# Folding Wq and Wk with the feature projection at the start of a kernel, and loading and splitting the first operands of its second stage ahead

## The chip, the cores and the metric

The kernel runs on one core of a Trainium2 chip. The metric is the device time of one execution in microseconds (us); shown is the median of several. Engines are TensorE (PE in the profile, its weight loads PEld), VectorE (DVE), ScalarE (ACT), GpSimd (POOL) and the DMA queues that SyncE (SP) and GpSimd issue into.

## The reference, cut to what matters

The input x is (8, 512, 256), eight batches of 512 tokens. It is normalised, and two branches are added to it.

```python
xn = layernorm(x)
# branch 1, linear attention: 16 heads of 64, features of 64
q, k, v = heads(xn @ Wq), heads(xn @ Wk), heads(xn @ Wv)
qf, kf = relu(q @ proj) + 1e-6, relu(k @ proj) + 1e-6      # proj is 64 x 64, the same for all heads
kv, k_sum = kf^T v, sum_n kf                               # per head
branch1 = ((qf kv) / (qf . k_sum + 1e-6)) @ Wo + bo
# branch 2: a transformer layer on xn
y = xn + softmax_attention(rmsnorm(xn, g1), wq, wk, wv, wo)   # 16 heads of 16, causal
branch2 = y + moe(rmsnorm(y, g2), gate, w1, w2, w3)           # 4 experts, top 2
out = x + branch1 + branch2
```

Since a head's features are relu(xn Wq_h proj), the kernel needs only the folded weights Wq_h proj and Wk_h proj. They are FP32 matrices of 256 x 1024. For products in the faster format (fp32r) each operand is kept as two parts: a "high" part, a cast of it, and a "low" part, the difference. A product then is three matmuls (`mm3`, L105 to L107).

## The kernel before, in words

The kernel has three stages, each a function with a block of its own; at the end of a block all engines wait for one another.

**softmax_attention** goes through the eight batches as a pipeline of four steps that are worked on at once. `program` (L666) calls `part(eng, f, m, e, t, par)` on every engine: f is the batch whose "front" is made (statistics, xr, its turn xrT, the projections, rotation, qk), m the one whose row maxima are taken, e the one whose exponentials and products with v are made, t the one in the tail (on2, o2T, wO, y2). In the first two calls, (0, None, None, None) and (1, 0, None, None), there are no exponentials; in the second TensorE does the whole front of batch 1 and then batch 0's maxima. `order` writes out, the same for every engine, in what order the pieces of a part come. The maxima go through three banks of PSUM (MAXB, from 1), a custom operation or a reduction on VectorE for each (L598, L594). In the last calls f, then m, then e are None. y2 of a batch is stored to device memory (L324).

On SP the lead-in loads ident, mask, g1, wq, wk, wv, wo (of the softmax attention), cos and sin, and then calls `load_ahead` (L2106), which loads Wq of the linear attention (1 MB) and two copies of proj into `pblk`, as a block diagonal. VectorE's `prepare_weights` (L634), called behind the statistics of batch 0 and ahead of its xr, waits for g1, cos, sin and all four weights. ScalarE zeroes the stacks qs and kp (L629, L630), the second pair after the first front's xrT casts. Batch f+1 of x is loaded by GpSimd. Projections' low parts go over VectorE (L565, L585), high parts over ScalarE (L491, L487). q and k go through device memory into stacks: SP's L319 stores, L340 to L350 load, and L329 places the negated maxima.

**linear_attention** begins with a preparation. SP loads Wk, Wv, Wo, sel, then waits for all y2 and loads y2 of batch 0 (`r1`), bo, g2 and the gate. TensorE, for Wq and then Wk, makes 16 transposes (L1732), waits for copies of them to SBUF (half by ScalarE, L1758, half by VectorE, L1805), makes 16 FP32 products with pblk (L1741, two records each), and ScalarE and VectorE make high and low parts (L1764, L1812). ScalarE casts Wv (L1761) and Wo (L1768), GpSimd makes their low parts (L1783, L1787). GpSimd loads x of batch 0 (L1617). VectorE takes its statistics (L1295), GpSimd the root (L1604), VectorE makes xn (L1309), TensorE turns it (L956), ScalarE and VectorE make xnT's parts (L1157, L1321). VectorE also zeroes hm and KV (L1820 to L1830), makes r1 = y2 + xn (L1316) with its statistics (L1426 to L1438), SEL and G. Its order is: copy of Wq's turn, hm and KV, copy of Wk's turn, split of WQ, statistics and xn, split of WK, xnT, r1 and its statistics, SEL, G.

Then `program` runs the batches. TensorE's `pe_part` makes for each of four row tiles two ring units with WK and two with WV, in two banks of PSUM in turn; unit u waits for unit u-2 to be evacuated (kf by VectorE, L1349; va by ScalarE, L1176). Also in this loop, by "units", the experts' weights are scaled, split and stored to `w_scratch`. **experts** follows, with 67 tiles of gathered rows.

Of the kernel before, what the change touches and what calls it, by code (L numbers as in the profile page):

```python
# [109 lines left out]
def softmax_attention(nc, x, g1, wq, wk, wv, wo, ident_d, mask_d, cos_d, sin_d, qk_d, y2_d, y2_stored, ident, load_ahead, zero_ahead):  # L110
# [8 lines left out]
    rows_of = (P, P, WV)  # L119

    with ExitStack() as ctx:
# [5 lines left out]

        identb = sb("identb", [P, 2, P], BF16)
# [5 lines left out]
        wA = [sb(f"wA{i}", [P, KT, WQK + WV], F32R) for i in range(2)]  # L134
# [4 lines left out]
        x_sb = sb("x_sb", [P, NJ, D])  # L139
# [7 lines left out]
        xr = sb("xr", [P, NJ, D])  # L147
        xrT = [sb(f"xrT{i}", [P, KT, S], F32R) for i in range(2)]
        rc = sb("rc", [P, NJ, WQK])
        rs = sb("rs", [P, NJ, WQK])  # L150
        qr = sb("qr", [P, NJ, WQK])
# [3 lines left out]
        qk = sb("qk", [P, 2, 3, S], F32R)  # L155
        qs = [sb(f"qs{i}", [P, NU, S], F32R) for i in range(2)]
        kp = [sb(f"kp{i}", [P, 2, NKV, S], F32R) for i in range(2)]
# [4 lines left out]
        prob = sb("prob", [P, 2, 4, 1280])  # L162
        oT = sb("oT", [P, 2, S])
# [7 lines left out]
        FRONT, MAXB, EXPB, PVB, TAILB = 0, 1, 4, 6, 7  # L171

        ident_loaded = sem("ident_loaded")
# [129 lines left out]

        def sync_part(sp, f, m, e, t, par):
            if f is not None and e is None:
# [46 lines left out]
        def pe_part(pe, f, m, e, t, par):  # L352
            for what, n, k in order(f, m, e, t):
# [35 lines left out]
                elif what == "max":  # L389
                    j, heads = MUNITS[k]  # L390
                    i = 6 * n + k
                    if i == 0 and isinstance(m, int) and m < 2:
                        pe.wait_ge(ones_loaded[par], 32)
# [21 lines left out]
                elif what == "exp":  # L415
                    i = 5 * n + k
                    if i == 0:
                        pe.wait_ge(shift_loaded, 32 * (e + 1))
# [60 lines left out]
        def act_part(act, f, m, e, t, par):  # L479
            for what, n, k in order(f, m, e, t):  # L480
# [13 lines left out]
                elif what == "exp":  # L494
                    i = 5 * n + k
                    act.wait_ge(exp_psum, NX * e + i + 1)
# [169 lines left out]
        def program(eng, part):  # L666


            part(eng, 0, None, None, None, 1)
            part(eng, 1, 0, None, None, 0)  # L670
            part(eng, 2, 1, 0, None, 1)
# [5 lines left out]
            part(eng, None, None, B - 1, B - 2, 0)  # L677
            part(eng, None, None, None, B - 1, 1)

# [3 lines left out]
        def _(sp):  # L683
# [14 lines left out]
        def _(pe):  # L698
            pe.wait_ge(ident_loaded, 16 * 2)
            program(pe, pe_part)  # L700

        @block.scalar
        def _(act):
            act.wait_ge(pool_ready, 1)
            zero_stacks(0)
            program(act, act_part)

        @block.gpsimd
        def _(pool):
# [10 lines left out]
            program(pool, pool_part)  # L720
# [7 lines left out]
def linear_attention(nc, x, wk, wv, wo, bo, sel_d, g2, gate, w1, w2, w3, route, y2_d, xf_d, w_d, out, ident, pblk, qs,  # L728
                     plan, ahead_loaded, y2_stored, z_stored, r1_stored, xf_stored, wh_stored, wl_stored, ahead):
# [15 lines left out]
    with ExitStack() as ctx:  # L745
# [5 lines left out]

        bob = sb("bob", [P, D])
        mhalf = sb("mhalf2", [P, NJ])

        WQ, WK, WV = ([sb(f"{n}{i}", [P, KT, INNER], F32R) for i in range(2)] for n in ("WQ", "WK", "WV"))

        w_at = nc.sbuf_base - 4 * WEXP
# [3 lines left out]
        xn = sb("xn", [P, NJ, D])  # L761
# [7 lines left out]
        xnT = [sb(f"xnT{i}", [P, KT, S], F32R) for i in range(2)]  # L769
# [73 lines left out]
        wk_loaded = sem("wk_loaded")  # L843
        wv_loaded = sem("wv_loaded")
        wo_loaded = sem("wo_loaded")
        turned = sem("w_turned")
        turned_copied = sem("w_turned_copied")
# [1329 lines left out]
```

## Time and profile before

| | us |
|---|---|
| median of 3 runs | 1603.94 |
| lowest, highest | 1603.54, 1605.7 |
| the profiled execution, its own time | 1612.61 |
| its span in the trace | 1610.8 |
| softmax attention, in the trace | 0 to 520 |
| linear attention | 521 to about 1112 |
| experts | about 1112 to 1611 |

| engine | busy, us | share |
|---|---|---|
| TensorE | 1484.0 | 92% |
| VectorE | 883.7 | 55% |
| ScalarE | 620.4 | 39% |
| GpSimd | 421.2 | 26% |

Mean granted clock of TensorE: 0.958 of 2.4 GHz. Times in the rows are microseconds from the start of the span, the mean duration of one instruction is in ns. A row of a timeline gives start, duration, engine, line, operation, what it writes and reads, how many instructions are merged in it, and in brackets how long the engine was idle before it and what ended that.

### The profile page before, as it was taken

What the parts mean: (1) busy time and instruction counts of PE and PEld (TensorE: products, weight loads), DVE (VectorE), ACT (ScalarE), POOL (GpSimd) and SP (SyncE); (2) the same over time, 40 slices, a digit from 0 to 9 for tenths busy, and PEclk for the clock granted to TensorE, in tenths of its full rate; (3) what the DMA queues carried; (4) which work ended last, traced back from release to release, by engine and by line L of the source; (5) the groups of instructions that cost most, each with busy time, mean ns of one, the idle gap of its engine ahead of it and who ended that gap; (6) DMA issues with size and microseconds to landing.
All of it is one profiled execution on the core that took longest, in us unless ns stands there. A gap on an engine that the chain in (4) does not pass through costs nothing. (4 is left out here: it accounts for less than half of the span.)

```text
span 1610.8 us, 27693 instructions
## 1 busy us (share of the span) xinstructions
PE 1484.0 (92%) x10088; PEld 1188.9 (74%) x10088; DVE 883.7 (55%) x2204; ACT 620.4 (39%) x1272; POOL 421.2 (26%) x331
## 2 busy tenths in 40 slices
PE   3899999999997799999999999966999999999997
PEld 2666676666655678787886888856888888888886
DVE  5878778778741656646546456484333333333332
ACT  4044554554554333424324232220333334333333
POOL 3011011001000324335334252211333333333332
PEclk8689999999998799999999999978999999999999
DMA  4625534632601543434334322133922222222222
GB/s 120 123 51 101 99 60 82 121 76 38 114 2 30 173 140 116 125 99 151 109 108 125 111 90 59 15 130 113 300 39 36 41 35 39 41 34 41 37 38 27
DMA packets 95986, 136.27 MB, mean 85 GB/s; under 512 B 12160, under 2 KB 62848, under 8 KB 95856
## 3 DMA queue, kind: packets, MB, share of 16 engines
q1 hardware_dynamic: 76464, 104.34, 25.0%
q0 software_dynamic: 19392, 30.16, 10.2%
q8 instruction: 87, 1.43, 0.4%
q14 instruction: 43, 0.35, 0.1%
HBM read 78.72 MB, written 55.18 MB: 83 GB/s over the span
## 5 line engine op out<-in xcount | busy, mean ns | idle before, releaser
L1945 PE MATMUL ps<-W,xT 128*128 x1206 | 318.3, 399 | 1.1 <-DMA W<-w_scratch 1.1
L508 ACT ACTIVATE prob<-ps 128x512 f32<-128x512 f32 x320 | 188.2, 600 | 176.9 <-PE ps L432 173.3
L1945 PEld LDWEIGHTS ps<-W,xT 128*128 128x128 f32 x1206 | 213.4, 189 | 36.8 <-issue 1.5
L2041 DVE TENSOR_TENSOR h<-sl,ps 128x256 f32<-128x256 f32 x201 | 84.7, 421 | 276.3 <-ACT sl L2011 276.3
L1920 POOL DMA_INDIRECT out<-yo,qs x67 | 106.3, 1587 | 299.5 <-ACT yo L2023 289.5
L400 PE MATMUL ps<-kp,qs 128*128 128x512 f32 (+3 forms) x512 | 176.8, 402 | 6.2 <-DVE maxs L598 6.2
L2011 ACT ACTIVATE sl<-ps 128x256 f32<-128x256 f32 x201 | 77.0, 383 | 242.3 <-PE ps L1945 242.3
L598 DVE CUSTOM_DVE_ANT_0 ps<-ps,causal 128x512 f32<-128x512 f32 (+1 forms) x256 | 156.0, 640 | 24.1 <-PE ps L400 23.2
L400 PEld LDWEIGHTS ps<-kp,qs 128*128 128x128 f32 x512 | 96.3, 208 | 62.8 <-DVE maxs L598 24.7
L426 PE MATMUL ps<-qs,kp 128*128 128x512 f32 (+3 forms) x512 | 137.6, 334 | 1.4 <-DMA qs<-negT 1.4
L105 PE MATMUL ps<-W,hT 128*128 x402 | 129.7, 323 | 0.0
L107 PE MATMUL ps<-W,hT 128*128 x402 | 113.2, 282 | 0.0
L106 PE MATMUL ps<-W,hT 128*128 x402 | 113.0, 281 | 0.0
L1642 POOL TENSOR_TENSOR QS<-qs,QS 128x512 fp32r<-128x512 f32 x60 | 77.3, 1302 | 73.4 <-ACT QS L1162 73.4
L426 PEld LDWEIGHTS ps<-qs,kp 128*128 128x128 f32 x512 | 89.9, 193 | 8.4 <-ACT prob L508 4.5
L444 PE MATMUL ps<-prob,v 128*32 128x512 f32 (+3 forms) x1024 | 88.0, 441 | 1.2 <-ACT prob L508 1.1
L2045 DVE TENSOR_TENSOR hT<-ps,hT 128x256 fp32r<-128x256 f32 x201 | 84.0, 418 | 0.6 <-ACT hT L2017 0.6
L432 PE MATMUL ps<-identb,maskb 128*128 128x256 bf16 (+1 forms) x320 | 84.1, 263 | 0.0
L594 DVE TENSOR_REDUCE maxs<-ps 128x2 f32<-128x512 f32 (+1 forms) x128 | 69.5, 555 | 22.6 <-PE ps L404 20.7
L106 PEld LDWEIGHTS ps<-W,hT 128*128 128x128 f32 x402 | 76.6, 191 | 0.0
L105 PE MATMUL ps<-KW,QS 128*128 128x256 f32 x256 | 74.3, 290 | 2.3 <-DVE QS L1580 1.4
L1958 PE MATMUL ps<-ident,h 128*128 128x128 f32 x402 | 76.3, 271 | 0.0
(252 smaller groups left out, 3260.7 us busy)
## 6 DMA issues: line engine op xcount, KB each, us to landing
W<-w_scratch SPq DMA_DIRECT2D x72, 256.0 KB, 6.0
qs<-qk_scratch SPq DMA_DIRECT2D x96, 128.0 KB
rt<-in_L_ffn_w SPq DMA_DIRECT2D x24, 384.0 KB, 3.8
w_scratch<-whi SPq DMA_DIRECT2D x24, 384.0 KB, 4.3
w_scratch<-wlo SPq DMA_DIRECT2D x24, 384.0 KB, 2.8
qk_scratch<-qk SPq DMA_DIRECT2D x16, 512.0 KB, 5.7
kp<-qk_scratch SPq DMA_DIRECT2D x96, 64.0 KB
x_sb<-in_L_attn_x POOLq DMA_DIRECT2D x8, 512.0 KB, 4.6
```

The costliest lines, as they stand in the source:

```text
L105: nc.tensor.matmul(out, lh, rh, start=start, stop=False)
L106: nc.tensor.matmul(out, lh, rl, start=False, stop=False)
L107: return nc.tensor.matmul(out, ll, rh, start=False, stop=stop)
L400: last = nc.tensor.matmul(ps[:, MAXB + i % 3, x * w:(x + 1) * w], qs[par][:, n, j * P:(j + 1) * P], kp[par][:, a, n // 2, 0:w], start=(x = ...
L426: nc.tensor.matmul(ps[:, banks[i % len(banks)], at:at + w], kp[1 - par][:, a, n // 2, kt * P:(kt + 1) * P], qs[1 - par][:, n, kt * P:], st ...
L432: nc.tensor.matmul(diag, maskb[:, 0, :], identb[:, 0:len(starts), :], start=False, stop=True).then_inc(exp_psum, 1)
L444: last = nc.tensor.matmul(ps[32 * s:32 * s + 32, PVB, i * P:], v32[vp][:, i, n, :], prob[:, n % 2, s, P_OFF[i]:P_OFF[i] + w], start=(i == ...
L508: nc.scalar.activation(o, w, ACT.Exp, scale=HD ** -0.5).then_inc(exp_done, 1)
L598: last = nc.vector.tensor_tensor_reduce(scores, scores, causal[:, S - w:S], 1.0, -3.0e38, ALU.add, ALU.max, maxs[:, j, c:c + 1])
L1920: pool.indirect_dma_start(out, bass.IndirectOffsetOnAxis(ap=idx[:, i:i + 1], axis=0), yo[i % NY], None, compute_op=ALU.add).then_inc(added ...
L1945: last = nc.tensor.matmul(ps[:, HB + s % 3, :], l, r, start=(n == 0), stop=(n == 5))
L2041: nc.vector.tensor_tensor(h32[s % 2], sl[s % 2], ps[:, HB + s % 3, 256:512], ALU.mult).then_inc(h_ready, 1)
```

## The change

- The two matrices are given to the kernel transposed, as (128, 8 x 256), so that no transposes are needed. Wq's load and proj's are issued behind wv of the softmax attention, ahead of wo, cos and sin; a load of Wk (into a part of `prob`, not used yet) follows them.
- TensorE's first work is `pe_fold(0)`: 16 FP32 products for Wq into banks 3, 5, 6 and 7. `pe_fold(1)` for Wk stands at the head of the part that has batch 0's maxima, and waits for four pairs of copies.
- ScalarE makes, behind the first and behind the second part, two copies of each of the four banks: a cast (high) and a full copy.
- GpSimd, behind the second part, makes the low part of both in place and stores high and low (four transfers of 1 MB) to `wqk_scratch` in device memory.
- ScalarE's first exponential waits for these stores; the third maximum of batch 0 waits for the first copies of Wk's fold.
- SP loads the four parts into their places in the linear attention, in the part with the last maxima. In the next part it loads Wv and x of batch 0. Some tensors of the softmax attention are placed anew for this.
- In front of the last part ScalarE casts Wv and GpSimd makes its low part.
- The linear attention's preparation loses the turns, folds, splits of WQ, WK, WV, and the loads of Wk, Wv and x. VectorE's order there becomes: statistics, xn, xnT, hm and KV, r1 and its statistics, SEL, G. The split of Wo and all else stays.

```diff
+        def pe_fold(pe, i):
+            if i:
+                pe.wait_ge(wkT_loaded, 16)
+                pe.wait_ge(fold_copied, len(FOLDB))
+            else:
+                pe.wait_ge(ahead_loaded, 16 * 3)
+            for c, bank in enumerate(FOLDB):
+                kt, half = divmod(c, 2)
+                for p in range(NP_ // 2):
+                    at = (half * (NP_ // 2) + p) * D + kt * P
+                    last = nc.tensor.matmul(ps[:, bank, p * P:(p + 1) * P], (wqT, wkT)[i][:, at:at + P], pblk[:],
+                                            start=True, stop=True)
+                last.then_inc(fold_psum, 1)
+
+        def act_fold(act, i):
+            for c, bank in enumerate(FOLDB):
+                act.wait_ge(fold_psum, len(FOLDB) * i + c + 1)
+                nc.scalar.copy(folded[i][0][:, c * 512:(c + 1) * 512].bitcast(F32R), ps[:, bank, :])
+                nc.scalar.copy(folded[i][1][:, c * 512:(c + 1) * 512], ps[:, bank, :]).then_inc(fold_copied, 1)
+
+        def pool_fold(pool, i):
+            hi, lo = folded[i]
+            pool.wait_ge(fold_copied, len(FOLDB) * (i + 1))
+            nc.gpsimd.tensor_tensor(lo.bitcast(F32R), lo, hi, ALU.subtract).then_inc(fold_lo, 1)
+            pool.wait_ge(fold_lo, i + 1)
+            for h in range(2):
+                pool.dma_start(wqk_d[i, h], folded[i][h]).then_inc(fold_stored, 16)
+
         def sync_part(sp, f, m, e, t, par):
+            if f is None and m is not None:
+                sp.wait_ge(front_evac, NF * B)
+                sp.wait_ge(parts_stored, 16 * 3 * B)
+                sp.wait_ge(fold_stored, 16 * 4)
+                for i, w in enumerate((LWQ, LWK)):
+                    for h in range(2):
+                        sp.dma_start(w[h][:].rearrange("p k n -> p (k n)").bitcast(F32), wqk_d[i, h]).then_inc(wqk_in, 16)
+            elif f is None and e is not None:
+                sp.wait_ge(exp_psum, NX * e)
+                sp.dma_start(wv_raw[:], lin_wv.rearrange("(k p) n -> p k n", p=P)).then_inc(wv_loaded, 16)
+                sp.dma_start(xn[:], x_v[0]).then_inc(x2_loaded, 16)
...
         def pe_part(pe, f, m, e, t, par):
+            if first(m):
+                pe_fold(pe, 1)
...
+                    if first(m) and MAXB + i == FOLDB[0]:
+                        pe.wait_ge(fold_copied, len(FOLDB) + 1)
...
+                    if first(e) and i == 0:
+                        act.wait_ge(fold_stored, 16 * 4)
...
+        def act_late(act):
+            act.wait_ge(wv_loaded, 16)
+            nc.scalar.copy(LWV[0][:], wv_raw[:]).then_inc(wv_hi, 1)
+
+        def pool_late(pool):
+            pool.wait_ge(wv_hi, 1)
+            nc.gpsimd.tensor_tensor(LWV[1][:], wv_raw[:], LWV[0][:].bitcast(F32), ALU.subtract).then_inc(wv_ready, 1)
...
+            load_ahead(sp)
+            sp.dma_start(wkT, wkT_d).then_inc(wkT_loaded, 16)
             sp.dma_start(on2[:, 0:KT, :], wo.rearrange("(k p) n -> p k n", p=P)).then_inc(weights_loaded, 16)
             sp.dma_start(cos[:].rearrange("p j c -> p (j c)"), cos_d).then_inc(consts_loaded, 16)
             sp.dma_start(sin[:].rearrange("p j c -> p (j c)"), sin_d).then_inc(consts_loaded, 16)
-            load_ahead(sp)
...
-            turned_copy(0)
+            dve_stats(dve, 0)
+            dve_xn(dve, 0)
+            dve_turn(dve, 0)
             nc.vector.memset(epsb[:], LIN_EPS)
...
-            turned_copy(1)
-            split(0)
-            dve_stats(dve, 0)
-            dve_xn(dve, 0)
-            split(1)
-            dve_turn(dve, 0)
             dve_r1(dve, 0)
```

## Rows read from the trace of the kernel before

**Rows 1.** Busy time by stretch around the border; columns as in the first line.
```profile
core 0: us, PE busy (x) PEld busy (x) DVE busy (x) ACT busy (x) POOL busy (x), PEclk, DMA share, GB/s
520.00:541.00 21.00, 15.15 (x84) 14.57 (x85) 10.28 (x30) 5.65 (x5) 3.41 (x4) 0.66 0.76 257
541.00:562.00 21.00, 14.40 (x53) 11.40 (x52) 15.36 (x26) 6.78 (x9) 12.53 (x6) 0.72 0.34 99
```
**Rows 2.** Timeline of TensorE at the border.
```profile
520.86 3.65 PE L1732 MATMUL ps<-ident,qs 128*128 128x128 f32 x16 [1.57 <-PEq L121]
...
536.61 6.72 PE L1741 MATMUL ps<-pblk,qf 128*128 128x128 f32 x32 [3.67 <-DVE WQ L1812]
...
548.87 0.77 PE L105 MATMUL ps<-WK,xnT 128*128 128x512 f32 x1 [2.55 <-DVE xnT L1321]
...
555.96 0.51 PE L105 MATMUL ps<-WV,xnT 128*128 128x512 f32 x1 [2.19 <-DVE kf L1349]
```
**Rows 3.** Timeline of VectorE at the border.
```profile
526.09 1.71 DVE L1824 CAST KV<-hm 128x256 fp32r<-128x256 f32 x8
...
536.38 1.39 DVE L1295 BATCH_NORM_STATS2 st<-xn 128x6 f32<-128x256 f32 x4
...
539.56 5.59 DVE L1309 TENSOR_SCALAR xn<-xn,mv,inv 128x256 f32<-128x256 f32 x4 [1.16 <-POOL inv L1604]
...
548.53 1.21 DVE L1316 TENSOR_TENSOR r<-r,xn 128x1024 f32<-128x1024 f32 x1
...
551.63 2.55 DVE L1437 TENSOR_TENSOR ms<-mv 128x4 f32<-128x4 f32 x1
...
555.22 1.28 DVE L1349 TENSOR_SCALAR kf<-ps 128x512 f32<-128x512 f32 x2
```
**Rows 4.** Timeline of GpSimd at the border.
```profile
539.51 4.52 POOL L1783 TENSOR_TENSOR WV<-va,WV 128x2048 fp32r<-128x2048 f32 x1
...
548.85 5.31 POOL L1787 TENSOR_TENSOR WO<-rt,WO 128x2048 fp32r<-128x2048 f32 x1 [4.60 <-ACT WO L1768]
```
**Rows 5.** Timeline of TensorE in the lead-in.
```profile
12.91 1.94 PE L373 MATMUL ps<-ident,xr 128*128 128x128 f32 x8 [12.91 <-DVE xr L558]
16.25 0.69 PE L105 MATMUL ps<-wA,xrT 128*128 128x384 f32 x1 [1.40 <-DVE xrT L565]
...
20.25 0.45 PE L105 MATMUL ps<-wA,xrT 128*128 128x384 f32 x1
...
22.27 0.34 PE L105 MATMUL ps<-wA,xrT 128*128 128x384 f32 x1
...
36.06 1.94 PE L373 MATMUL ps<-ident,xr 128*128 128x128 f32 x8 [7.92 <-DVE xr L558]
```
**Rows 6.** DMA issues from 518 to 535: queue, count, KB each, median us to landing.
```profile
y_scratch<-y SPq DMA_DIRECT2D x1, 512.0 KB, 3.3
```
**Rows 7.** Timeline of ScalarE before the border.
```profile
506.42 0.58 ACT L514 COPY oT<-ps 128x512 f32<-128x512 f32 x1 [2.48 <-PE ps L444]
509.22 0.59 ACT L517 CAST o2T<-ps 128x512 fp32r<-128x512 f32 x1 [2.21 <-PE ps L469]
```
**Rows 8.** Timeline of VectorE, one maximum of batch 1.
```profile
101.29 0.73 DVE L598 CUSTOM_DVE_ANT_0 ps<-ps,causal 128x512 f32<-128x512 f32 x1
```
**Rows 9.** Timeline of GpSimd at the same time.
```profile
100.85 0.87 POOL L664 TENSOR_TENSOR qr<-rc,rs 128x320 f32<-128x320 f32 x1 [8.41 <-DVE vnew L579]
```
**Rows 10.** DMA issues of the first 16 us, as rows 6.
```profile
qs<-in_L_attn_Wq SPq DMA_DIRECT2D x1, 1024.0 KB, 5.9
...
cos<-in_cos SPq DMA_DIRECT2D x1, 32.0 KB, 4.3
```
**Rows 11.** Timeline of VectorE in the lead-in.
```profile
8.92 0.23 DVE L636 CAST identb<-ident 128x128 bf16<-128x128 f32 x1
```
**Rows 12.** Timeline of ScalarE in the lead-in.
```profile
28.18 0.58 ACT L487 CAST qk<-ps 128x512 fp32r<-128x512 f32 x1 [1.32 <-PE ps L385]
```
**Rows 13.** Busy time by stretch in the lead-in, columns as in rows 1.
```profile
56.00:84.00 28.00, 26.30 (x77) 16.75 (x75) 26.10 (x78) 0.00 (x0) 0.00 (x0) 0.50 0.46 87
...
92.00:116.00 24.00, 22.49 (x162) 16.54 (x164) 17.64 (x53) 13.30 (x25) 3.92 (x5) 1.00 0.13 30
```

More of the change, by code:

```diff
@@ L119, in softmax_attention @@
     rows_of = (P, P, WV)
+    wqT, wkT_d, pblk, ahead_loaded, wqk_d, lin_wv = fold
+    LWQ, LWK, LWV, xn, _, wqk_in, wv_ready, x2_loaded = linear
     with ExitStack() as ctx:
@@ L126, in sem @@
             return ctx.enter_context(nc.semaphore(name))
+        x_sb = sb("x_sb", [P, NJ, D])
+        xr = sb("xr", [P, NJ, D])
+        xrT = [sb(f"xrT{i}", [P, KT, S], F32R) for i in range(2)]
+        rc = sb("rc", [P, NJ, WQK])
+        rs = sb("rs", [P, NJ, WQK])
+        qr = sb("qr", [P, NJ, WQK])
+        qk = sb("qk", [P, 2, 3, S], F32R)
+        wA = [sb(f"wA{i}", [P, KT, WQK + WV], F32R) for i in range(2)]
+        qs = [sb("qs0", [P, NU, S], F32R)]
+        wv_raw = nc.alloc_sbuf_tensor_at("wv_raw", [P, KT, INNER], F32, offset=nc.sbuf_base)
+        kp = [sb("kp0", [P, 2, NKV, S], F32R)]
+        qs.append(sb("qs1", [P, NU, S], F32R))
+        kp.append(sb("kp1", [P, 2, NKV, S], F32R))
         identb = sb("identb", [P, 2, P], BF16)
@@ L162, in softmax_attention @@
         prob = sb("prob", [P, 2, 4, 1280])
+        prob_flat = prob[:].rearrange("p a s n -> p (a s n)")
+        FW = KT * INNER
+        folded = [[prob_flat[:, (2 * i + h) * FW:(2 * i + h + 1) * FW] for h in range(2)] for i in range(2)]
+        wkT = prob_flat[:, 4 * FW:5 * FW]
         oT = sb("oT", [P, 2, S])
@@ L495, in act_part @@
                     i = 5 * n + k
+                    if first(e) and i == 0:
+                        act.wait_ge(fold_stored, 16 * 4)
                     act.wait_ge(exp_psum, NX * e + i + 1)
@@ L664, in pool_part, with program @@
                 nc.gpsimd.tensor_tensor(qr[:, j, :], rc[:, j, :], rs[:, j, :], ALU.add).then_inc(roped, 1)
-        def program(eng, part):
+        def program(eng, part, early=None, late=None):
             part(eng, 0, None, None, None, 1)
+            if early:
+                early(eng, 0)
             part(eng, 1, 0, None, None, 0)
+            if early:
+                early(eng, 1)
             part(eng, 2, 1, 0, None, 1)
@@ L698, in _ @@
         def _(pe):
+            pe_fold(pe, 0)
             pe.wait_ge(ident_loaded, 16 * 2)
@@ L719, in _ @@
             nc.gpsimd.memset(zrow[:], 0.0).then_inc(pool_ready, 1)
-            program(pool, pool_part)
+            program(pool, pool_part, lambda eng, i: i and [pool_fold(eng, n) for n in range(2)], pool_late)
         @block.vector
@@ L1292, in dve_stats @@
             ln_steps.start(n)
-            dve.wait_ge(x_loaded, 16 * (n + 1))
+            if first(n):
+                dve.wait_ge(first_loaded, 16)
+            else:
+                dve.wait_ge(x_loaded, 16 * n)
             for j in range(NJ):
@@ L1722, in _ @@
         def _(pe):
[L1723 to L1744 removed]
             pe_turn(pe, 0)
[L1746 removed]
+            pe.wait_ge(wqk_in, 16 * 4)
+            pe.wait_ge(wv_ready, 1)
             pe.wait_ge(ones_ready, 1)
@@ L2169 @@
     arrays = {f"in_{n}": np.ascontiguousarray(inputs[n]) for n in _INS}
+    for n in ('L0_attn_Wq', 'L0_attn_Wk'):
+        arrays[f"in_{n}"] = np.ascontiguousarray(inputs[n].T.reshape(NP_, P, D).transpose(1, 0, 2).reshape(P, NP_ * D))
     arrays |= {f"in_{n}": a for n, a in constants().items()}
```

127 lines of the change are left out of this document (35 added, 92 removed).

## The prediction

> **What bounds the kernel now.** I read the page first: TensorE is busy nearly throughout, and the chain that ended last is TensorE work of the experts, so whatever comes before acts on the time only by when it lets the next stage start. Then the table of stretches around the border of the two attentions. In the 42 us from 520 to 562 the mean granted clock is 0.66 and 0.72, and no engine is busy all the time [rows 1]: this is a chain, not a load. The timeline of TensorE shows it: block start at 520.86 (16 transposes of Wq), 32 records of products with the projection, the same for Wk, and the first product of the batch loop (x with WK) only at 548.87; then a stop until 555.96, when VectorE empties the first ring bank [rows 2]. VectorE's timeline shows who is late there: it has to do x's statistics, xn, the split of WK, then r1 and its statistics, and reaches the first kf at 555.22 [rows 3]. GpSimd's two splits lie beside it [rows 4]. After 562 the products run without a break, so 555.96 is the anchor for the end of the border. The other place is the lead-in, 0 to 92 us, where TensorE waits for VectorE, and where the change puts its new work.
>
> **The border: what it removes.** The turns, the folding products, the copies and splits of WQ and WK, and the split of Wv all leave the border; x of batch 0 is already on chip. What stays, on the times of before (block start 520.8):
> - statistics and the root on GpSimd: from 536.38 to the start of xn at 539.56 is 3.2 [rows 3], so 524.0
> - xn: 5.59 in the trace, but GpSimd's Wv split holds from 539.51 for 4.52 [rows 3, 4], and only some 1.1 follows its end; four instructions are 1.4 without it: 525.4
> - eight transposes, two copies, two differences: the same chain at the start of the kernel, from 12.91 to the first product at 16.25, is 3.3 [rows 5]: 528.7
> - on VectorE then KV's casts, 1.71 [rows 3], with some 0.8 for the memsets beside them: 531.2
> - r1, its statistics, SEL and G up to the first kf: 548.53 to 555.22 is 6.7, of which 2.40 is one 128x4 operation that took 2.55 until GpSimd's WO split ended [rows 3, 4]: 4.3 remain.
>
> Unhindered that is 535.5. But the WO split comes earlier too. ScalarE reaches its cast at about 528.2 (1.9 long), so GpSimd runs the split from 530.1 to about 535.4 (5.31 in the trace, of which r1's 1.21 held it up at first [rows 3, 4]). Nothing that reads two SBUF operands gets through on VectorE in that time, so r1 starts at 535.4, kf at 539.7, and the bank is free at 540.4. Whether KV's casts are held as well, no row shows; if so, 0.9 of them and all behind them follow 535.4, TensorE starts WK's products at 536.3 and the second pair of banks at 541.6. So the place of 555.96 moves to 540.4 or 541.6: 15.6 or 14.4 gained. In the second case TensorE does not stop between the pairs, and does not run half of the second pair at the slow clock; I add 0.7 and take **15.1**, with ends at 13 (y2 is late) and 17.
>
> The Trainium skill, "SBUF — State Buffer", section "Who interferes with whom", says that casts in a two-port mode and operations with two SBUF inputs wait for the whole of a GpSimd instruction, and that those with one input in PSUM don't. By it the casts are held, and the border would give 14.4 plus the clock's part. The trace agrees with it for xn and for the 128x4 operation [rows 3, 4].
>
> y2: its last store lands 3.3 after issue [rows 6], about 523.4, and its load then waits behind only WO and sel instead of four weights, so it is there before 530. Earlier it was also no limit.
>
> **The moved loads and the split of Wv.** The four loads of folded weights (1 MB each) and of Wv and x are issued on SP in the last steps of the softmax attention. Queued behind them are the shift and the store of y2 of the same steps, which by the row of the second busy stretch (257 GB/s at a share of 0.76, so 338 GB/s [rows 1]) wait up to 12.4 us and are wanted some 30 us later: nothing. ScalarE's new cast of Wv (1.9) starts after the last oT copy, 507.00, and ends at 508.9; the next thing on ScalarE is released at 509.22 [rows 7]. Cost 0, and 0.3 from costing something; if Wv landed late everything behind it would move. GpSimd's split of Wv (4.5) lies over two differences and two copies of the tail, all with their source in PSUM. The custom maxima from PSUM show no change beside a GpSimd operation (0.73 at 101.29, with GpSimd from 100.85 for 0.87) [rows 8, 9]: 0, bounded above by 3.7 (end of the split at 513.5 against a difference due at 509.84).
>
> **The lead-in: what it adds.**
> - Loads. Wq and Wk (1 MB each) now go ahead of wo, cos and sin. Before, Wq was issued at 5.2 and landed 5.9 later, at 11.1; cos 4.3 after issue [rows 10]. With another MB at 338 GB/s sin is the last to land, at 11.1 + 3.1 = 14.2. VectorE's preparation waits for it; before, it began at 8.92 without waiting [rows 11], and the rows of xr come behind it. So xr is late by 5.3: 18.2 instead of 12.91.
> - Folding of Wq: 16 FP32 products, 32 records, 6.7 at the slow clock (the 32 from 536.61 take 6.72 [rows 2]). It starts when Wq is there, near 10, and ends before 18: hidden by the loads. It has TensorE running earlier. Before, TensorE started at 12.91, and twelve products from 16.25 to 20.25 were 0.33 apart; the nine steps after are 0.22 apart with a pause in them [rows 5]. If the products of the first front run fast from the start, they and the transposes win about 2.8 back. Front 0 then ends 2.5 late, else 5.3.
> - Eight copies of 128x512 on ScalarE behind front 0's last copy (28.18 + 0.58 [rows 12], now 31.3), 0.5 each in a row, estimated from the 0.58 of a single one: 35.3. TensorE may only then fold Wk: 6.7 to 42.1. Behind this wait in TensorE's order is front 1, before at 36.06 [rows 5]: 6.0 late. The fast clock again gives back 2.8 of it: **3.3** late at the start of the maxima. If neither comes, 8.7; if the second fold runs at the fast clock, 0.
> - The second eight copies lie on an idle ScalarE; the third maximum needs only the first pair of them, which is there within 1.1 of ScalarE's last qk copy, while VectorE takes over 1.3 for two maxima: 0.
> - GpSimd: two splits of 4.5 and four stores of 1 MB in a stretch where it does nothing, VectorE being busy 26.10 of 28 us, the DMA share 0.46 [rows 13]. The stores are 12.4 us of full share beside the 12.9 there; 25 us fit into the 29 until the next stacks and the first exponentials are due: 0, at most 9 (stores at half that rate).
>
> **Sum.** +3.3 - 15.1 = -11.8 us. The profiled execution took 1612.6 (span 1610.8), the median is 8.7 lower; the shift is applied to either: 1600.8 and **1592.1**. The clock may fall and rise elsewhere by a few us.
>
> **Rivals.**
> 1. Cold lead-in: TensorE's fold does not carry over to the fronts; 8.7 late, net -6.4, 1597.5. For it: before, TensorE ran slow from 12.91 to 20.25 and the new work is followed by a wait both times. 0.22.
> 2. Cheap lead-in: loads land sooner or the second fold is fast; about 0, net -15, 1589. 0.13.
> 3. Stores and stack loads share the queues' engines: up to 9 between the maxima and the first exponentials, 1597 to 1601. The four stores begin just when the stack loads do. 0.08. The Trainium skill, "DMA: Bandwidth & Descriptors", section "Issuing engines are not separate DMA queues", has such transfers interleave on the same 16 engines; it makes this delay possible and gives no size for it.
> 4. Lock on everything VectorE does: the two splits hold the maxima for 9.0 and Wv's split the tail for 3.7, which eats all: 1604.8, no change. [rows 8, 9] speak against it. 0.04.
> 5. Slower: the gates in the lead-in leave the clock low beyond the maxima. Place: the stretch after 92, where TensorE is busy 22.49 of 24 us at granted 1.00, whereas from 56 to 84 it was 0.50 [rows 13]. There a half clock costs about half a us for each us; it decides from some 24 us of it on, and over 40 us it is +20: 1612. 0.05. It was low before and came back by itself, which speaks against.
> 6. The loads of the folded weights or x come late and the border stays as it was: 1604 to 1607. 0.03.
>
> **How the numbers follow.** Forecast 0.45, rivals as given. Below 1587 or above 1600.5 lies at most 0.15 to 0.2. About 0.2% (3.2 us) is what a measurement of this kernel can tell from no change: faster 0.87, same 0.07, slower 0.06.
>
> **What would show it.** Front 1's first transpose near 42; the maxima beginning some 3.3 later than before and then in the same rhythm; VectorE idle from 9.0 to about 14; last y2 copy at 523.3; the stop before the third ring unit gone or ending at 544 to 545 (545 = 541.6 + 3.3), against 555.96; r1 starting when GpSimd's WO split ends. It is wrong if the exponentials wait for stores, if maxima lengthen beside GpSimd, or if the granted clock stays at half past 100.

## The result and the profile after

| | before | after |
|---|---|---|
| median, us | 1604.74 (4 runs, 1603.54 to 1605.7) | 1593.01 (4 runs, 1590.3 to 1594.79) |
| profiled execution, us | 1612.61 | 1592.1 |
| its span | 1610.8 | 1590.3 |
| mean granted clock | 0.958 | 0.969 |

The ratio is 0.9924, with an interval of 0.991 to 0.9939: 11.7 us less, against 11.8 forecast, and a time of 1593.0 against 1592.1. A second set of runs of the same kernel, beside the last experiments, gave 1589.98 (6 runs, 1588.31 to 1592.42) against 1604.16 (11 runs) of before, ratio 0.9916 (0.99 to 0.9931). A median of this kernel thus moves by 3 us from set to set; what is worth 1 to 3 us is read below from places in the trace.

The two profiled executions differ by 20.5 us of span, and the trace says where. At the start of the block of the linear attention they are only 0.4 apart. At the third ring unit (x with WV) after is 15.5 ahead. At the last turn of xn of the batch loop it is 20.2 ahead (988.3 before, 968.1 after), and to the end of the span both take 622. So 15.1 is the border up to the third unit, and 4.7 more came inside the batch loop, where nothing was changed. Of these, 1.5 come in the third unit itself: from its first product to the next unit's it takes 4.45 before (555.96 to 560.41) and 2.96 now (540.46 to 543.42), since most of its products were 0.43 apart before and are 0.23 apart now. At the first turn of xn inside the loop (598.12 before, 580.76 after) 1.9 of the 4.7 are there; the other 2.8 come over the batches behind it and are not located.

Busy time by stretch of the kernel after, to be held against [rows 1, 13]:
```profile
core 0: us, PE busy (x) PEld busy (x) DVE busy (x) ACT busy (x) POOL busy (x), PEclk, DMA share, GB/s
520.00:541.00 21.00, 7.77 (x22) 5.94 (x23) 16.42 (x48) 2.97 (x3) 7.79 (x6) 0.59 0.58 179
541.00:562.00 21.00, 21.00 (x158) 17.25 (x157) 5.72 (x17) 6.16 (x10) 4.90 (x4) 1.00 0.45 140
56.00:84.00 28.00, 24.09 (x85) 14.42 (x84) 26.88 (x83) 2.24 (x5) 6.10 (x4) 0.81 0.92 247
92.00:116.00 24.00, 22.47 (x158) 16.90 (x157) 18.52 (x56) 12.61 (x23) 4.29 (x5) 0.96 0.17 34
```
The border has shrunk to one stretch of 21 us, in which TensorE mostly waits for VectorE; from 541 it is busy without a break. In the lead-in the stores and the second split lie in the stretch from 56 to 84 (DMA share 0.92 instead of 0.46), and the mean clock there is higher, not lower.

The last copy of y, before and after, which serves as a landmark below:
```profile
519.33 0.69 DVE L625 COPY y<-ps 128x512 f32<-128x512 f32 x1 [3.02 <-PE ps L107]
```
```profile
519.01 0.69 DVE L692 COPY y<-ps 128x512 f32<-128x512 f32 x1 [1.78 <-PE ps L107]
```
The timeline of TensorE at the border, against [rows 2], of which the first line here is one more of the kernel before (the start of its fourth unit):
```profile
560.41 0.40 PE L105 MATMUL ps<-WK,xnT 128*128 128x512 f32 x1
```
and after:
```profile
525.21 1.97 PE L1028 MATMUL ps<-ident,xn 128*128 128x128 f32 x8 [6.23 <-DVE xn L1382]
...
535.20 0.76 PE L105 MATMUL ps<-WK,xnT 128*128 128x512 f32 x1 [8.03 <-DVE KV L1840]
...
540.46 0.64 PE L105 MATMUL ps<-WV,xnT 128*128 128x512 f32 x1
...
543.42 0.39 PE L105 MATMUL ps<-WK,xnT 128*128 128x512 f32 x1
```
VectorE's, against [rows 3]:
```profile
520.54 1.41 DVE L1368 BATCH_NORM_STATS2 st<-xn 128x6 f32<-128x256 f32 x4 [0.84 <-PEq L124]
...
523.77 1.38 DVE L1382 TENSOR_SCALAR xn<-xn,mv,inv 128x256 f32<-128x256 f32 x4 [1.20 <-POOL inv L1677]
...
528.84 6.00 DVE L1840 CAST KV<-hm 128x256 fp32r<-128x256 f32 x8
534.91 0.40 DVE L1846 MEMSET hm<- 64x8 f32 x4
535.32 1.22 DVE L1389 TENSOR_TENSOR r<-r,xn 128x1024 f32<-128x1024 f32 x1
...
538.44 0.16 DVE L1510 TENSOR_TENSOR ms<-mv 128x4 f32<-128x4 f32 x1
...
539.64 0.68 DVE L1422 TENSOR_SCALAR kf<-ps 128x512 f32<-128x512 f32 x1
```
And GpSimd's, against [rows 4], with the split of Wv in the tail before it:
```profile
509.36 4.51 POOL L759 TENSOR_TENSOR WV<-wv_raw,WV 128x2048 fp32r<-128x2048 f32 x1 [113.29 <-ACT WV L755]
...
529.68 4.61 POOL L1818 TENSOR_TENSOR WO<-rt,WO 128x2048 fp32r<-128x2048 f32 x1 [5.87 <-ACT WO L1805]
```
The eight casts of KV take 6.00 instead of 1.71 [rows 3]. Five of them have started when GpSimd's split starts; the sixth starts 0.18 behind it and takes 4.58 instead of 0.28, to the split's end at 534.3; the last two follow. TensorE's wait of 8.03 ends on them, and everything on VectorE behind them is 4.3 late. The third unit follows the second without a stop.

The lead-in on TensorE, against [rows 5]:
```profile
10.89 5.88 PE L334 MATMUL ps<-pblk,qs 128*128 128x128 f32 x32 [10.89 <-DMA pblk<-in_L_attn_proj]
18.25 1.07 PE L434 MATMUL ps<-ident,xr 128*128 128x128 f32 x8 [1.48 <-DVE xr L625]
20.87 0.44 PE L105 MATMUL ps<-wA,xrT 128*128 128x384 f32 x1 [1.56 <-DVE xrT L632]
21.15 0.34 PE L106 MATMUL ps<-wA,xrT 128*128 128x384 f32 x1
21.33 0.34 PE L107 MATMUL ps<-wA,xrT 128*128 128x384 f32 x1
...
35.73 5.42 PE L334 MATMUL ps<-pblk,prob 128*128 128x128 f32 x32 [4.68 <-ACT prob L342]
40.99 1.04 PE L434 MATMUL ps<-ident,xr 128*128 128x128 f32 x8
```
On VectorE, the first instruction behind the late loads and the first maximum (L665), against [rows 11]:
```profile
14.26 0.23 DVE L703 CAST identb<-ident 128x128 bf16<-128x128 f32 x1 [5.21 <-DMA sin<-in_sin]
...
54.97 0.69 DVE L665 CUSTOM_DVE_ANT_0 ps<-ps,causal 128x512 f32<-128x512 f32 x1
```
The products of the first front are 0.18 apart from the third on, where before twelve of them were 0.33 apart; the fold of Wk is followed by front 1's transposes with no wait between. ScalarE in the tail, against [rows 7]:
```profile
507.38 1.90 ACT L755 CAST WV<-wv_raw 128x2048 fp32r<-128x2048 f32 x1
509.70 0.58 ACT L584 CAST o2T<-ps 128x512 fp32r<-128x512 f32 x1 [0.41 <-PE ps L534]
```

### The profile page after: what moved, and what is told of

It reads as the page before. It is cut to its first block and busy times, and to the rows that moved or that the text cites. A ratio compares the mean times of both kernels' runs of the same rounds, so it can differ in the third digit from the quotient of the medians.

```text
span 1590.3 us, 27645 instructions
## 1 busy us (share of the span) xinstructions
PE 1461.3 (92%) x10056; PEld 1171.7 (74%) x10056; DVE 874.7 (55%) x2198; ACT 621.9 (39%) x1282; POOL 430.9 (27%) x336
## 5 line engine op out<-in xcount | busy, mean ns | idle before, releaser
L463 PE MATMUL ps<-kp,qs 128*128 128x512 f32 (+3 forms) x512 | 172.2, 388 | 8.5 <-DVE maxs L665 7.5
L665 DVE CUSTOM_DVE_ANT_0 ps<-ps,causal 128x512 f32<-128x512 f32 (+1 forms) x256 | 155.9, 639 | 24.1 <-PE ps L463 23.2
L463 PEld LDWEIGHTS ps<-kp,qs 128*128 128x128 f32 x512 | 92.1, 199 | 65.3 <-issue 24.6
L106 PEld LDWEIGHTS ps<-W,hT 128*128 128x128 f32 x402 | 76.8, 191 | 0.0
L105 PEld LDWEIGHTS ps<-W,hT 128*128 128x128 f32 x402 | 76.2, 189 | 0.5 <-issue 0.5
```

The costliest lines, as they stand in the source:

```text
L105: nc.tensor.matmul(out, lh, rh, start=start, stop=False)
L106: nc.tensor.matmul(out, lh, rl, start=False, stop=False)
L463: last = nc.tensor.matmul(ps[:, MAXB + i % 3, x * w:(x + 1) * w], qs[par][:, n, j * P:(j + 1) * P], kp[par][:, a, n // 2, 0:w], start=(x = ...
L665: last = nc.vector.tensor_tensor_reduce(scores, scores, causal[:, S - w:S], 1.0, -3.0e38, ALU.add, ALU.max, maxs[:, j, c:c + 1])
```

## The experiments

Theory: the border's length is set by what is left on VectorE, and the WO split on GpSimd holds that (KV's casts here, r1 where it meets the split); the lead-in's price is the late xr, less what the fast clock gives back. Rivals: the lead-in costs more than 3 us of the total, Wv's part is worth nothing, the clock does not carry over from the fold, whatever is taken at the border comes back at the next wait.

Below, "first maximum" and "negT" are the starts in the lead-in. "Border" is from the start of the last copy of y (L692 in after) to the start of the third ring unit, "to KV" from the same copy to the first transposes of KV; these two don't depend on what the lead-in did. The landmark has one flaw: before and in e6_wv_at_border the last twelve products ahead of it are 0.21 apart, in the twelve other traces 0.12, so that it stands 1.2 later in those two. Counted from the start of ScalarE's last copy of oT instead, the border is 49.5 before, 33.6 after and 39.0 in e6.

| run | first maximum | negT | border | to KV | median, us (runs) | ratio to before |
|---|---|---|---|---|---|---|
| before, profiled | 52.23 | 81.42 | 36.63 | 71.29 | | |
| after | 54.97 | 82.49 | 21.45 | 54.27 | 1593.01 (4) | 0.991 to 0.9939 |
| e11_after_again | 56.48 | 84.30 | 21.45 | 54.28 | 1589.98 (6) | 0.99 to 0.9931 |
| e1_no_lead_in | 52.40 | 80.83 | 21.44 | 54.27 | 1593.11 (6) | 0.9891 to 0.9942 |
| e2_short_fold | 57.38 | 84.89 | 21.45 | 54.40 | 1596.7 (9) | 0.9921 to 0.9962 |
| e3_loads_back | 58.23 | 85.75 | 21.45 | 54.41 | 1590.72 (6) | 0.9887 to 0.9938 |
| e4_folds_moved | 51.23 | 79.96 | 21.44 | 54.25 | 1589.29 (6) | 0.9876 to 0.992 |
| e12_folds_moved_again | 52.28 | 81.95 | 21.44 | 54.47 | 1589.08 (6) | 0.989 to 0.9926 |
| e6_wv_at_border | 56.43 | 83.65 | 25.67 | 58.39 | 1597.83 (11) | 0.993 to 0.9964 |
| e5_wo_split_behind | 55.20 | 82.42 | 17.07 | 52.10 | 1593.72 (6) | 0.9904 to 0.9945 |
| e8_kv_in_gap | 54.90 | 82.42 | 20.12 | 55.03 | 1594.86 (6) | 0.9914 to 0.9956 |
| e7_all | 53.84 | 82.59 | 15.56 | 52.26 | 1590.78 (6) | 0.9882 to 0.992 |
| e9_wo_own_buffer | 55.27 | 84.46 | 17.07 | 49.82 | 1588.9 (6) | 0.9892 to 0.9925 |
| e10_all_own_buffer | 53.20 | 81.96 | 15.59 | 48.30 | 1582.41 (5) | 0.9849 to 0.9886 |

The border column repeats to 0.01 in the seven traces (of five kernels) that share it; the lead-in's columns move by up to 2 us between executions of one kernel (after and its repetition). The sets of runs are four: the first result; e1, e2, e3 and e6; e4, e5, e7 and e8; e9 to e12. Only the last has after itself beside the others, so elsewhere the ratio to before is what compares.

### No lead-in work
```diff
-                pe_fold(pe, 1)
...
-            load_ahead(sp)
-            sp.dma_start(wkT, wkT_d).then_inc(wkT_loaded, 16)
...
-            pe_fold(pe, 0)
```
In place of the copies and low parts, ScalarE fills the four buffers with zeros and GpSimd stores them (not shown).

> The changed kernel without the work in the lead-in: neither the loads of Wq, Wk and proj, nor the two folds on TensorE, nor the copies from PSUM, nor GpSimd's splits. ScalarE fills the four buffers with zeros after the second part and GpSimd stores them, so the linear attention works with zero weights for q and k; all at the border is as in the changed kernel. It bounds what the lead-in costs. Theory (the lead-in delays the maxima by 2.7 us, which the trace of the changed kernel shows): the first maximum returns to 52.2 us and the time is 2.7 us below the changed kernel, about 1590 us, ratio to the kernel before 0.9905. Rival (the clock that the folds bring gives it back during the maxima, where the changed kernel's first exponential is only 1.1 us later than before): first maximum at 52.2 us all the same, but the time within 1 us of the changed kernel's 1593.

Up to the border the lead-in's work costs 2.3 against after's first profile (last copy of y at 516.74 against 519.01) and 4.5 against its second (521.23), around the 3.3 of the sum. In the total it does not show: 1593.11 is the same as after's first median. The rival's time came, but not its reason, since the gain in place is still there at the border. From the first turn of the batch loop to its last this execution took 391.7 (578.5 to 970.2), after's 387.3 (580.8 to 968.1), after's repetition 385.4 (583.0 to 968.4). The range of that stretch, 6.3, is larger than what the lead-in costs.

### The first fold a quarter long
```diff
-                for p in range(NP_ // 2):
+                for p in range(NP_ // 2 if i else 1):
...
```


> The changed kernel with a first fold of a quarter of its products (4 instead of 16; the copies read the same quarter of a bank four times, so Wq's fold is wrong); all loads, copies and waits are as they were. Theory (TensorE's early work carries the fast clock into the first front): the first front's products are 0.33 us apart instead of 0.175, its last one ends some 2 us later, and the first maximum comes 2 to 3 us after the changed kernel's 54.97; time 1594 to 1596 us. Rival (the front is fast for another reason, time since the start or the later begin): products stay 0.175 us apart, the first maximum stays at 55.0, time 1593 us.

TensorE of this kernel:
```profile
11.15 2.07 PE L334 MATMUL ps<-pblk,qs 128*128 128x128 f32 x8 [11.15 <-DMA pblk<-in_L_attn_proj]
18.52 1.94 PE L438 MATMUL ps<-ident,xr 128*128 128x128 f32 x8 [5.29 <-DVE xr L629]
21.85 0.69 PE L105 MATMUL ps<-wA,xrT 128*128 128x384 f32 x1 [1.40 <-DVE xrT L636]
```
Three quarters less work in front, and the front is slower: transposes 1.94 instead of 1.07, the first ten or so products 0.32 apart against 0.17, the first maximum 2.4 later. So TensorE was fast in after's front because of the fold ahead of it. Whether the fold's length did it or the wait behind the fold is not separated: the short fold also leaves 5.29 of wait ahead of xr, the long one 1.48.

### Wq, Wk and the projection loaded last
```diff
-            load_ahead(sp)
-            sp.dma_start(wkT, wkT_d).then_inc(wkT_loaded, 16)
...
             sp.dma_start(sin[:].rearrange("p j c -> p (j c)"), sin_d).then_inc(consts_loaded, 16)
+            load_ahead(sp)
+            sp.dma_start(wkT, wkT_d).then_inc(wkT_loaded, 16)
```


> The changed kernel with wo, cos and sin loaded ahead of Wq, proj and Wk again. Theory (the first fold is next late: TensorE has it ahead of the first front): VectorE's preparation begins at 8.9 instead of 14.3 us and xr is ready at 12.8, but TensorE folds from about 11.5 to 17.4 and begins the front then, 0.9 us before the changed kernel's 18.25; time 1592 us. Rival (the order of the loads is the cost of the lead-in): the first front begins at 13 us and the maxima at 50 us, time 1588 us.

The timeline of its TensorE:
```profile
13.05 6.70 PE L334 MATMUL ps<-pblk,qs 128*128 128x128 f32 x32 [13.05 <-DMA pblk<-in_L_attn_proj]
19.59 1.04 PE L434 MATMUL ps<-ident,xr 128*128 128x128 f32 x8
```
I missed this one in its sign: the projection now lands at 13.05, the fold stands in front of the transposes and ends at 19.75, and front 0 comes 1.3 later than in after. With the stall for sin gone, the fold is the next thing late. The maxima begin 3.3 later, of which 1.0 is the second fold (6.46 instead of 5.42); the last copy of y is 3.7 later (522.67). The median is, all the same, not above after's.

### The folds where TensorE waits anyway
Loads as in the last one; the first fold behind front 0, the second in four pieces behind maxima 5, 8, 11 and 14, the last piece in bank 4 instead of bank 3, with the waits and copies moved to fit.
```diff
-            if first(m):
-                pe_fold(pe, 1)
...
+                    if first(m) and i in FOLD_AT:
+                        pe_fold(pe, 1, FOLD_AT.index(i))
```


> The changed kernel with wo, cos and sin loaded first again, the first fold behind the first front in TensorE's order, and the second fold in four pieces between maxima of batch 0 (banks 5, 6, 7 and 4). Theory (a fold costs only where something stands behind it): the first front begins at 12.9 us, the first fold lies in the wait before the second front, which then begins at 36 us and runs on the fast clock, so the first maximum comes at 50 us instead of 54.97; the four pieces of the second fold lie in TensorE's slack in the maxima; batch 0's negated maxima at 79 us instead of 82.5, time 1589 us. Rival (at the slow clock the maxima keep TensorE as busy as VectorE, 3.52 us a unit for both, so the second fold's 6.8 us are paid in full there): first maximum at 50 us, negated maxima at 83 us or later, time 1593 us or more.

Front 0 is back at 12.90, the maxima begin at 51.23, 3.7 before after's, and the last copy of y is 2.6 earlier. One part did not come: the second front was to run fast, and it starts slow.
```profile
27.60 4.69 PE L341 MATMUL ps<-pblk,qs 128*128 128x128 f32 x32
35.72 1.29 PE L439 MATMUL ps<-ident,xr 128*128 128x128 f32 x8 [3.43 <-DVE xr L632]
```
Behind the fold TensorE waits 3.43 for xr, and the front's first fourteen products are 0.32 apart; in the three other runs with this lead-in (e12, e7, e10) it is eight to nineteen of the 24. In after, 1.48 of wait followed the first fold and none the second, and both fronts were fast. Run again beside after:

> Change: none against e4 (loads back, first fold behind front 0, second in four pieces among the maxima), run again beside after. Theory (the lead-in's order is worth 2.5 us): 2 to 4 below after in the same runs, block start near 517.9. Rival (total time does not follow the lead-in, as with e1, where no folds at all gave 1593): within 1 of after.

In that pair it is 2.6 earlier at the last copy of y (518.65 against 521.23), and 1589.08 against 1589.98 in the total: the medians lie inside each other's ranges. Both pairs agree on the place, but e7 and e10, below, have the same lead-in and reach the last copy of y at 519.40 and 518.45, while after in its two profiles, e5, e8 and e9, with the old lead-in, lie between 519.01 and 521.23. Over all of them the moved folds are 1.7 earlier on average, with ranges that overlap, and the time does not separate them.

### Wv loaded, cast and split at the border again
```diff
+            sp.dma_start(va_k, wv_d.rearrange("(k p) n -> p k n", p=P)).then_inc(wv_loaded, 16)
...
+            nc.scalar.copy(WV[0][:], va_k).then_inc(wv_hi_made, 1)
...
+            nc.gpsimd.tensor_tensor(WV[1][:], va_k, WV[0][:].bitcast(F32), ALU.subtract).then_inc(wv_ready, 1)
```


> The changed kernel with Wv's part undone: loaded, cast and split at the border as in the kernel before, ahead of Wo; x of batch 0 stays ahead. Theory (GpSimd's splits are what VectorE waits for at the border: KV's casts were held for 4.3 us by the split of Wo): now two splits follow one another, 9.1 us in all, and ScalarE's cast of Wo comes 2 us later; VectorE's r1 begins 4 to 5 us later than at 535.3, the third unit of the ring starts at 544 to 545.5 instead of 540.5 us; time 1596.5 to 1598 us. Rival (the split of Wv is hidden beside work that VectorE can do): no change, 1593 us.

The timeline of VectorE in this kernel:
```profile
531.53 10.32 DVE L1849 CAST KV<-hm 128x256 fp32r<-128x256 f32 x8
542.33 1.22 DVE L1392 TENSOR_TENSOR r<-r,xn 128x1024 f32<-128x1024 f32 x1
```
and of GpSimd:
```profile
532.36 4.63 POOL L1823 TENSOR_TENSOR WV<-va,WV 128x2048 fp32r<-128x2048 f32 x1 [5.94 <-ACT WV L1809]
...
537.12 4.58 POOL L1827 TENSOR_TENSOR WO<-rt,WO 128x2048 fp32r<-128x2048 f32 x1
```
Two splits in a row make 10.32 of the casts: the sixth is held by the first split (4.60), the seventh gets through between them (0.29), the eighth is held by the second (4.57). The border is 4.2 longer, or 5.5 counted from the last copy of oT, so moving Wv is worth a good 4 of the 15. In the total, 1597.83 lies 4.7 and 7.1 above e1 and e3 of the same set, which share after's border, but only 1.1 above e2, which shares it too; the sign is clear, the size is not.

### The WO split behind the root
```diff
-            pool.wait_ge(wo_hi_made, 1)
-            nc.gpsimd.tensor_tensor(WO[1][:], wo_raw, WO[0][:].bitcast(F32), ALU.subtract).then_inc(wo_split, 1)
             pool.wait_ge(bob_loaded, 16)
             pool_rnorm(pool, 0)
+            pool.wait_ge(wo_hi_made, 1)
+            nc.gpsimd.tensor_tensor(WO[1][:], wo_raw, WO[0][:].bitcast(F32), ALU.subtract).then_inc(wo_split, 1)
```


> The changed kernel with GpSimd's split of Wo behind its two steps for batch 0's r1 instead of ahead of them. Theory (the split holds VectorE's casts of KV for its whole length, and that sets when the loop begins): the eight casts take 1.7 us instead of 6.00, WK's first product comes 4.3 us earlier after the block's start (10.4 instead of 14.7 us after), the third unit of the ring 4 us earlier (16 instead of 20 us), and the time falls by 4 us to 1589 us. Rival (Wo's split is needed soon behind, and the experts' first unit waits for it): the loop begins earlier and then waits as long, no change of the time.

VectorE of this kernel at the border:
```profile
529.13 1.71 DVE L1840 CAST KV<-hm 128x256 fp32r<-128x256 f32 x8
531.31 1.23 DVE L1389 TENSOR_TENSOR r<-r,xn 128x1024 f32<-128x1024 f32 x1
```
The casts take 1.71 again and the border is 4.4 shorter, so the split was what held them. Yet only 2.2 of it is left at KV's transposes and nothing in the total (1593.72, where I expected 1589). TensorE a little later:
```profile
548.70 0.50 PE L105 MATMUL ps<-WK,xnT 128*128 128x512 f32 x1 [2.12 <-ACT va L1248]
```
and ScalarE:
```profile
546.42 0.93 ACT L1304 ACTIVATE whi<-rt,g2c 128x768 fp32r<-128x768 f32 x1 [6.41 <-DMA rt<-in_L_ffn_w]
```
WO's raw copy lies in rt, and so does the experts' first raw unit. Its load is issued at 542.89, when the split has ended, instead of 537.00; ScalarE stands 6.41 at the cast of that unit with the copies of va queued behind it, and TensorE waits for va.

### KV's casts in VectorE's waits
```diff
             dve_stats(dve, 0)
-            dve_xn(dve, 0)
-            dve_turn(dve, 0)
...
             nc.vector.memset(hm[:], 0.0).then_inc(zeros_ready, 1)
+            dve_xn(dve, 0)
...
             last.then_inc(zeros_ready, 1)
+            dve_turn(dve, 0)
```


> The changed kernel with VectorE's memset of hm and its casts of KV put ahead of xnT's differences, into its waits for GpSimd's root and for ScalarE's copies. Theory (same lock): the casts take 1.7 us, WK's first product comes some 6 us earlier (8.2 us after the block's start), r1 starts just ahead of the split of Wo and so holds it, but the 128x4 operation behind r1 is held until the split ends; the third unit of the ring comes 3.5 us earlier, time 1589.5 us. Rival (only r1's chain counts and it is held as before): the third unit of the ring at the same distance from the block's start, 20 us, time 1593 us.

VectorE of this kernel:
```profile
525.41 1.70 DVE L1839 CAST KV<-hm 128x256 fp32r<-128x256 f32 x8
...
530.31 5.34 DVE L1389 TENSOR_TENSOR r<-r,xn 128x1024 f32<-128x1024 f32 x1 [1.09 <-DMA r<-y_scratch]
```
and TensorE:
```profile
539.48 0.79 PE L105 MATMUL ps<-WV,xnT 128*128 128x512 f32 x1 [5.12 <-DVE kf L1422]
```
The casts are out of the split's way (WK's first product at 529.12), but y2 arrives at 530.3, the split has begun at 530.02, and now r1 is held, 5.34 for 1.2. Only 1.3 of the 3.5 I expected came at the third unit, and even that is gone behind it: TensorE stood 5.12 until 539.48, ran the third unit at the slow pace (most products 0.43 apart), and reached KV's transposes 0.8 later than after does. The median, 1594.86, is no lower than after's either, where I expected 1589.5. The load of y2, at 530.3, was the next thing late; in after it is hidden behind the held casts.

### All three, and the cause of what was given back


> All three moves together: loads and folds as in e4, KV's casts in the gaps, Wo's split behind. Theory (the moves add up, as they touch different waits): third unit of the ring 14 us after the block's start, 6 us less than in the changed kernel; with what e4 gives in the lead-in (3 us) the time is 1584 us. Rival (the lead-in's move gives nothing): 1587 us.

The border is 5.9 shorter, and 2.0 of that is left at KV's transposes, with the same wait for va (2.04 at 547.20). Another 1.6 of what is lost go behind that wait: the unit's products from 547.84 to 550.83 are 0.43 apart instead of 0.23. The total, 1590.78, misses the 1584 of the theory. So the next two kernels are e5 and e7 with WO's raw copy in the first half of qf:
```diff
-            else:
-                sp.wait_ge(wo_split, 1)
...
-        wo_raw = rt[:].rearrange("p (k n) -> p k n", k=NP_)
+        wo_raw = qf[:, 0:4, :].rearrange("p a (b n) -> p (a b) n", b=2)
...
+                if p == 0 and first(b):
+                    dve.wait_ge(wo_split, 1)
```


> Change: as e5 (the split of WO behind the root of r's norm), and the raw WO is loaded into the first half of qf instead of rt, so that the first raw load of the experts (L1328, also into rt) no longer waits for the WO split; nothing is left out. My theory of where e5's gain went: e5's third ring unit was 4.1 earlier than after's, but the split, ending at 542.86, let the load of rt start only at 542.89 instead of 537.00, ScalarE stood 6.41 at its cast of rt (until 546.42) with the copy of va queued behind, and TensorE waited 2.12 for va at 548.70. Then here: third unit 15.6 after block start, no wait of TensorE for va near 548, first transposes of KV 32.8 after the third unit as in after (e5: 35.0), so 4.1 ahead of after at 573.28; time 1589. Rival (the wait is ScalarE's load of work itself, or another wait stands right behind): 34 to 35 between the two, time as e5, 1593.

> Change: e7 (folds moved, WO split behind the root, KV casts in VectorE's waits) with the raw WO in the first half of qf; nothing is left out. Theory: third ring unit 14.1 after block start as in e7, first transposes of KV 32.8 behind it (e7: 36.7), so some 5.5 earlier than after from the border alone, and 0 to 3 from the lead-in: 1585 to 1587. Rival (the gain is given back at the next wait in any case, since after 562 another engine's chain sets the pace): 1591 as e7.

ScalarE in e9_wo_own_buffer:
```profile
541.33 0.94 ACT L1302 ACTIVATE whi<-rt,g2c 128x768 fp32r<-128x768 f32 x1
```
The cast of the raw unit has no wait ahead of it, TensorE none for va, and 32.75 from the third unit to KV's transposes (after 32.82, e5 35.03): the 4.4 are kept, as the theory said. With the rest, e10 reaches KV's transposes 6.0 sooner after the last copy of y than after does, with no unit slowed behind a wait (32.71 from the third unit on), and its time is 1582.41 (1580.8 to 1585.69) against 1589.98 (1588.31 to 1592.42) of after on the same chip; the runs don't overlap. e9 alone, 1588.9, can't be told from after by its time.

> Change: none, the kernel after as it is, beside the others on one chip, to see how far its profile and its median move from one set of runs to the next. By the scatter so far: 1593 within 2; the landmarks up to 560 us within 0.5 of the first profile (first maximum 54.97, block start 520.50, third ring unit 540.46), the rest within 3. If the border's 15.1 depended on the clock's state in one execution, the third unit would lie over 1 away from 20.0 behind block start.

The repetition kept the border to 0.01, but the lead-in was 1.5 to 2.2 later than in the first profile, over the 0.5 I had allowed.

## Why the prediction came out

- **Border, 15.1**: the mechanism was right, and the size came out of two misses that the equal numbers hide. The 15.1 of the forecast were 14.4 of place and 0.7 for the third unit at the slow clock. The trace has 15.1 of place (36.63 to 21.45 by the last copy of y: 15.2) and 1.5 for the clock, together 16.6 at the start of the fourth unit: most of before's third unit ran slow, not half of it. By its steps: statistics and root 3.2 (measured 3.23), xn 1.4 (1.38), the chain of turns to VectorE's end 528.7 (528.5), WO split 530.1 to 535.4 (529.68 to 534.3), KV's casts held or not, which was left open: held. The split ended 1.1 sooner than I put it, starting 0.4 sooner and taking 4.61 instead of the 5.31 of [rows 4] in which r1 had been in its way, and with it the whole held case is 1.1 sooner: WK's first product 535.20 for 536.3, third unit 540.46 for 541.6. That r1 began at 535.32 where I had 535.4 is a coincidence: I had it right behind the split, and it came behind the split's end, the last cast and the memsets. The Trainium skill, "SBUF — State Buffer", section "Who interferes with whom", named the casts as held and PSUM sources as free. Here the trace agrees with both: the cast that meets the split takes 4.58 instead of 0.28, and two differences from PSUM take 0.69 each while the Wv split runs, as before.
- **Lead-in, +3.3 at the maxima**: 2.7 in the first profile, 4.3 in the second. sin landed at 14.26 (14.2), the transposes of front 0 began at 18.25 (18.2) and front 1 at 40.99 (42.1, with the second fold at 6.7; it took 5.42); the fast pace carried over in both fronts. What was wrong is the step "in the same rhythm": a round of six maxima took 3.52 at half clock and 3.22 once the clock was granted in full from 68 on, so 1.7 were won back by negT. The step "stores: 0" held: the DMA share was near 1 to 80 us, the next loads of stacks were issued 6 later than before, but the first exponential came 7.99 behind negT against 7.94. As a term of the sum, though, the 3.3 were to be there at the end of the stage too (the last y2 copy at 523.3, from 520), and there the first profile is 0.3 earlier than before (519.01 against 519.33) and the second 1.9 later (521.23). In the first pair 2.7 at the maxima are 1.1 at negT and 0.5 at the last copy of oT (506.90 against 506.42), and the last twelve products ahead of the copy of y, 0.12 apart instead of 0.21, give 1.2 more. Why the clock is high for them is not shown. Against the kernel without the work (e1) the cost is 2.3 and 4.5, but there is only one trace of before, and it can't say where before usually stands.
- **Wv**: the tail was right. ScalarE's cast ended at 509.28, 0.4 before the next was released, and the last copy of y is not late.
- **Sum and total**: −11.8 against −11.7 measured in the first set and −14.2 in the second. That agreement to 0.1 is luck: the border gave 1.5 more than its term, the lead-in term is not in the total (a kernel without its work had the same median), and a median of this kernel moves by 3. What is shown is the border, by places in the trace and by the experiments that lengthen and shorten it. At KV's first transposes after is 17.3 ahead of before in its first profile (573.28 against 590.62) and 15.1 in its second (575.51). The two executions profiled first differ by 20.5; the one of before was itself 8 above its median, and where it lost them is open.
- **Rivals**: "cold lead-in" is refuted by the pace of both fronts, "cheap lead-in" in its mechanism by the first maximum at 2.7 and more (its amount, about 0, is within what the last copy of y shows), "stores" by the first exponential, as above; "lock on everything" by the maxima and differences beside the splits, "clock low past 92" by the clock of 0.96 there, "border unchanged" by the profile.
- Still open: why the batch loop takes 385 to 392 in executions that start it within 5 us of each other, and with it whether a lead-in earlier by 2.6 is ever worth 2.6.

## What to carry to other kernels

When a block's work is taken away, what is left on the engine that was late decides, and a split by GpSimd beside it can hold a cast (4.58 instead of 0.28) or an operation with two SBUF inputs (5.34 instead of 1.22) until it ends: put it where the other engine reads PSUM or waits. Before a split or cast is moved behind something, look at who loads next into the buffer it reads: here 2.2 and 3.9 us of gain were lost through one shared raw buffer, of the latter 1.6 by the slow clock behind the wait, and came back with another one. Three changes of which none showed in the total one by one (two of them 0.9 and 1.1 in the last set) were worth 7.6 us together there, once the wait behind them was taken away too.

## What the runs showed that I had not expected

Taking TensorE's work away made the stage slower (a fold of 2.07 instead of 5.88, and the first maximum 2.4 later). From 16 to 24 us the kernel before has a granted clock of 1.00, while its products there are 0.33 apart, twice the 0.18 of after's, which also has 1.00; so at the start of a kernel the spacing of the products has to be read, not the clock. And a row of casts of 0.28 each meets two GpSimd splits 0.13 apart with both: one cast is held by each, and only one gets through between them, 10.32 for 1.71 of work.
